# Causal masks of a decoder layer: products of 64x128 tiles for products of 64x64 tiles, clearing moved between engines, all five orders new

## The diff under test

The mask products now write all 128 partitions of a chunk, where each wrote 64. Their stationary operand is a window of 128 columns in a strip of 192, [zero, identity, zero] of 64 columns each, so that the identity lands in the first or the second half of the partitions; a product adds zeros to the other half. Their number, their moving operand and its columns are as before. The identity in bf16 is now made on GpSimd by one memset and one addition in place of one cast. Two of the three clearings of a stack (`blank1`, `blank2`) go from VectorE to GpSimd; `blank1` stands first there, and `zero0` moves behind `rows0`. The norms keep their engines. All five orders change: `x1` and `ctx0` are loaded earlier, `x2` and the rest of the context later, and the products of q, k, v and of the context stand elsewhere between the chunks.

```diff
 SP_ORDER = """
-    wq0 lsr0 square0 x0 wk0 cols0 wv0 x1 wx0 small0 x2 spread0.2 spread0 spread0.4 spread0.5 spread0.3 spread0.1
-    ctx2 ctx1 spread1 spread1.2 x3 spread1.5 spread1.1 spread1.4 spread1.3 wo0 res0 ctx0 wxv0 shift0 spread2.1
...
+    square0 lsr0 wq0 x0 x1 cols0 wk0 wx0 small0 wv0 ctx0 spread0 spread0.2 spread0.4 spread0.5 spread0.1 spread0.3
+    x2 spread1 x3 spread1.2 spread1.4 spread1.5 spread1.1 spread1.3 ctx3 wxv0 wo0 shift0 spread2.1 spread2 spread2.2
...
 PE_ORDER = """
-    lsr0 fold0 bias0 q0 k0 wx0 v0 q1 k1 v1 S0.2 S0 k2 S0.4 S0.3 q2 S0.1 S0.5 k3 S1.2 S1 S1.4 S1.3 c0 T0.2 T0 S1.1
-    T0.3 kx0 S1.5 T0.4 PV0 T0.1 T0.5 q3 S2.2 S2 PV0.1 S2.3 v2 S2.4 T1.2 v3 T1 S2.1 vx0 S2.5 z0 T1.3 T1.4 PV1 T1.5
...
+    lsr0 fold0 bias0 q0 k0 wx0 q1 v0 k1 kx0 S0.2 S0 v1 S0.3 S0.4 k2 S0.1 S0.5 q2 S1.2 S1 q3 S1.4 S1.3 c0 T0.2 T0
+    S1.1 T0.3 vx0 S1.5 T0.4 PV0 T0.1 T0.5 k3 S2.2 S2 PV0.1 S2.3 T1.2 T1 T1.3 v2 S2.1 S2.4 z0 S2.5 T1.4 vx1 T1.1 T1.5
...
 DVE_ORDER = """
-    blank1 blank0 lsrc0 folded0 biasc0 weight0.1 weight0.2 qlo0 klo0 bvrep0 blank2 wxc0 qlo1 max0.2 max0 klo1 max0.4
...
+    blank0 lsrc0 folded0 biasc0 weight0.1 bvrep0 qlo0 klo0 weight0.2 wxc0 qlo1 max0.2 max0 klo1 max0.3 max0.4 max0.1
...
 POOL_ORDER = """
-    zero0 rows1 xlo0 rows0 xlo1 consts0 xlo2 xlo3 zrow0 rows2 resc0 dev0 resc1 dev1 resc2 dev0.1 dev2 half0 delta0
...
+    blank1 rows1 xlo0 rows0 zero0 xlo1 consts0 blank2 xlo2 zrow0 xlo3 rows2 resc0 half0 dev0 resc1 resc2 dev1 dev0.1
...
-        identb = sb("identb", [P, P], BF16)
+        ident_wide = sb("ident_wide", [P, 3, EDGE], BF16)
...
             def causal_mask(c, target, mask, first):
 
+                columns_of = ident_wide[:].rearrange("p a e -> p (a e)")
                 for quarter in range(2):
                     for half in range(2):
                         r = slice(64 * half, 64 * half + 64)
-                        o = target[64 * quarter:64 * quarter + 64, half * 512:(half + 1) * 512]
                         n, at_b = (4, EDGE * quarter) if c in NARROW else (2, first + EDGE * quarter)
-                        o = o.rearrange("p (n w) -> p n w", n=n)[:, :, at_b:at_b + EDGE]
-                        last = nc.tensor.matmul(o, identb[r, 64 * half:64 * half + 64], mask[r, 0:n, :],
+                        o = target[:, half * 512:(half + 1) * 512].rearrange("p (n w) -> p n w", n=n)[:, :, at_b:at_b + EDGE]
+                        at_i = EDGE * (1 - quarter)
+                        last = nc.tensor.matmul(o, columns_of[r, at_i:at_i + P], mask[r, 0:n, :],
                                                 start=False, stop=True, skip_group_check=True)
...
+                link(nc.gpsimd.memset(ident_wide[:], 0.0))
                 pool.wait_ge(loaded["loaded_square"], 16)
-                nc.gpsimd.tensor_copy(identb[:], ident).then_inc(consts_ready, 1)
+                nc.gpsimd.tensor_tensor(ident_wide[:, 1], ident[:, 0:EDGE], ident[:, EDGE:P], ALU.add).then_inc(consts_ready, 1)
```

More of the change, by code:

```diff
@@ L34 @@
 SP_ORDER = """
-    wq0 lsr0 square0 x0 wk0 cols0 wv0 x1 wx0 small0 x2 spread0.2 spread0 spread0.4 spread0.5 spread0.3 spread0.1
-    ctx2 ctx1 spread1 spread1.2 x3 spread1.5 spread1.1 spread1.4 spread1.3 wo0 res0 ctx0 wxv0 shift0 spread2.1
-    spread2.5 spread2.2 spread2.3 spread2 spread2.4 ctx3 spread3.5 res1 shift1 spread3.2 res2 spread3.3 res3
-    spread3.1 wf0 spread3 spread3.4 shift2 shift3 store0 store0.1 store1 store1.1 store2 store2.1 store3 store3.1
+    square0 lsr0 wq0 x0 x1 cols0 wk0 wx0 small0 wv0 ctx0 spread0 spread0.2 spread0.4 spread0.5 spread0.1 spread0.3
@@ L39 @@
+    x2 spread1 x3 spread1.2 spread1.4 spread1.5 spread1.1 spread1.3 ctx3 wxv0 wo0 shift0 spread2.1 spread2 spread2.2
+    spread2.4 spread2.3 spread2.5 res0 wf0 ctx2 shift1 spread3.5 ctx1 spread3.3 res1 res2 spread3 spread3.1
+    spread3.4 res3 spread3.2 shift2 shift3 store0 store0.1 store1 store1.1 store2.1 store2 store3 store3.1
 """
 PE_ORDER = """
-    lsr0 fold0 bias0 q0 k0 wx0 v0 q1 k1 v1 S0.2 S0 k2 S0.4 S0.3 q2 S0.1 S0.5 k3 S1.2 S1 S1.4 S1.3 c0 T0.2 T0 S1.1
-    T0.3 kx0 S1.5 T0.4 PV0 T0.1 T0.5 q3 S2.2 S2 PV0.1 S2.3 v2 S2.4 T1.2 v3 T1 S2.1 vx0 S2.5 z0 T1.3 T1.4 PV1 T1.5
@@ L43 @@
-    T1.1 kx1 S3.2 S3 PV1.1 T2.2 xt0 T2 S3.3 kx2 S3.4 sc0 S3.1 S3.5 z1 T2.3 T2.4 PV2 T2.1 T2.5 vx1 g0 PV2.1 T3.2 xt1
-    zz0 T3 sc1 z2 kx3 T3.3 vx2 PV3 T3.4 g1 T3.1 zz1 T3.5 xt2 PV3.1 xx0 vx3 sc2 z3 kf0 g2 rf0 zz2 xt3 xx1 sc3 vf0 xx2
-    g3 kf1 zz3 rf1 kf2 vf1 xx3 rf2 vf2 kf3 rf3 vf3
+    lsr0 fold0 bias0 q0 k0 wx0 q1 v0 k1 kx0 S0.2 S0 v1 S0.3 S0.4 k2 S0.1 S0.5 q2 S1.2 S1 q3 S1.4 S1.3 c0 T0.2 T0
+    S1.1 T0.3 vx0 S1.5 T0.4 PV0 T0.1 T0.5 k3 S2.2 S2 PV0.1 S2.3 T1.2 T1 T1.3 v2 S2.1 S2.4 z0 S2.5 T1.4 vx1 T1.1 T1.5
@@ L46 @@
+    PV1 vx2 PV1.1 T2.2 S3.2 vx3 T2 z1 T2.3 xt0 T2.4 S3 sc0 T2.1 S3.3 kx1 S3.4 xt1 S3.1 PV2 T2.5 S3.5 g0 sc1 PV2.1
+    zz0 kx2 v3 z2 T3.2 g1 T3.3 T3 kx3 zz1 xx0 xt2 T3.4 T3.1 PV3 T3.5 sc2 PV3.1 kf0 z3 xx1 g2 rf0 zz2 vf0 xt3 sc3 kf1
+    xx2 g3 zz3 rf1 kf2 vf1 xx3 rf2 vf2 kf3 rf3 vf3
 """
 ACT_ORDER = """
-    xhi0 qhi0 xhi1 khi0 qhi1 xhi2 vpad0 khi1 xhi3 khi2 vpad1 qhi2 exp0.2 exp0 exp0.3 khi3 exp0.4 exp0.1 exp0.5 kxc0
-    qhi3 exp1.2 exp1 vpad2 vpad3 exp1.3 exp1.4 vxc0 exp1.5 exp1.1 exp2.2 kxc1 exp2 xtc0 kxc2 aexp0 exp2.3 exp2.4
@@ L50 @@
-    anrm0 exp2.1 exp2.5 vxc1 gc0 xtc1 exp3 exp3.2 aexp1 exp3.3 anrm1 kxc3 vxc2 gc1 exp3.4 exp3.1 exp3.5 xtc2 xxc0
-    aexp2 vxc3 anrm2 gc2 relu0 sq0 tanh0 xtc3 xxc1 aexp3 anrm3 xxc2 gc3 relu1 sq1 relu2 tanh1 xxc3 sq2 tanh2 relu3
-    sq3 tanh3 norm0.2 norm1.2 norm2.2 norm3.2
+    xhi0 xhi1 qhi0 khi0 qhi1 kxc0 khi1 xhi2 vpad0 xhi3 vpad1 qhi2 khi2 exp0.2 exp0 exp0.3 qhi3 exp0.4 exp0.1 exp0.5
+    vxc0 khi3 exp1.2 exp1 exp1.3 exp1.4 vpad2 exp1.1 vxc1 exp1.5 exp2.2 vxc2 exp2 vxc3 exp2.3 xtc0 exp2.4 exp2.1
@@ L53 @@
+    aexp0 xtc1 anrm0 kxc1 exp2.5 gc0 aexp1 anrm1 exp3.2 gc1 kxc2 vpad3 exp3.3 exp3 kxc3 xxc0 exp3.4 xtc2 exp3.1
+    exp3.5 aexp2 anrm2 relu0 xxc1 gc2 sq0 tanh0 xtc3 aexp3 anrm3 xxc2 gc3 relu1 sq1 relu2 tanh1 sq2 xxc3 norm0.2
+    tanh2 relu3 sq3 tanh3 norm1.2 norm2.2 norm3.2
 """
 DVE_ORDER = """
-    blank1 blank0 lsrc0 folded0 biasc0 weight0.1 weight0.2 qlo0 klo0 bvrep0 blank2 wxc0 qlo1 max0.2 max0 klo1 max0.4
-    max0.3 max0.1 max0.5 turn0 max1.2 max1 max1.4 max1.3 klo2 qlo2 cc0 max1.1 max1.5 klo3 turn1 out0 max2.2 max2
@@ new lines @@
+    max0.5 turn0 max1.2 max1 max1.4 max1.3 qlo2 klo2 max1.1 cc0 max1.5 qlo3 turn1 out0 max2.2 max2 max2.3 klo3
+    out0.1 max2.1 max2.4 max2.5 turn2 res0 out1 out1.1 max3.2 norm0 res1 max3 smax0 norm1 max3.3 max3.4 srec0 max3.1
+    out2 max3.5 smax1 turn3 out2.1 srec1 ress0 res2 norm0.1 norm2 ress1 mixk0 out3 smax2 out3.1 srec2 norm1.1 mixr0
+    res3 mixk1 norm3 ress2 gate0 smax3 norm2.1 srec3 mixr1 stat0 mixk2 ress3 mixr2 norm3.1 gate1 move0.2 mixk3 mixr3
+    gate2 stat1 stat2 gate3 move1.2 move2.2 stat3 move3.2
@@ L61 @@
 """
 POOL_ORDER = """
-    zero0 rows1 xlo0 rows0 xlo1 consts0 xlo2 xlo3 zrow0 rows2 resc0 dev0 resc1 dev1 resc2 dev0.1 dev2 half0 delta0
-    resc3 dev1.1 dev3 dev2.1 delta1 delta2 sum0 dev3.1 delta3 sum1 sum2 dev0.2 dev1.2 sum3 dev2.2 dev3.2
+    blank1 rows1 xlo0 rows0 zero0 xlo1 consts0 blank2 xlo2 zrow0 xlo3 rows2 resc0 half0 dev0 resc1 resc2 dev1 dev0.1
+    dev2 resc3 delta0 dev1.1 delta1 dev3 dev2.1 sum0 delta2 dev0.2 dev3.1 delta3 sum1 sum2 dev1.2 dev2.2 sum3 dev3.2
 """
```

## The program it belongs to

```python
q = split_heads(x @ Wq.T + bq); k = split_heads(x @ Wk.T + bk); v = split_heads(x @ Wv.T + bv)
q_lr = einsum('bhtd,hdr->bhtr', q, Wq_lsr); k_lr = einsum('bhtd,hdr->bhtr', k, Wk_lsr)
scores = einsum('bhir,bhjr->bhij', q_lr, k_lr) / sqrt(32)
scores = where(triu(ones, k=1), -inf, scores)
y = (softmax(scores) @ v) @ Wo.T + bo
x = layernorm(x + y)
x = layernorm(x + cross_attention(x, ctx, mask))      # softmax over 120 keys, then keys masked to 0
x = layernorm(x + sigmoid(xr @ W_r.T) * (square(relu(xk @ W_k.T)) @ W_v.T))   # xr, xk: x mixed with its left neighbour
```

## The kernel as it stood

| | |
|---|---|
| timed, three runs | 152.09, 155.82, 155.82 us |
| profiled execution | 152.42 us, span of the slowest core 150.6 us |
| spans of the eight cores | 147.2 to 150.6 us |
| TensorE busy | 128.6 us (85%), 1150 products |
| VectorE busy | 106.9 us (71%) |
| ScalarE busy | 60.7 us (40%) |
| GpSimd busy | 39.0 us (26%) |
| chain that ended last | TensorE 71%, VectorE 13%, DMA 4%, ScalarE 3%, issue 3%, GpSimd 2% |
| mask products on that chain | 6% |
| stack memsets on that chain | 5% |

### One profiled run, no edit

One profiled execution on the slowest core, in us unless ns is written; L12 is line 12 of the kernel. 1 busy time (PEld: TensorE's weight loads), 2 busy tenths in 40 slices (PEclk: granted clock), 3 DMA queues, 4 the chain that ended last, 5 costly groups with the idle time before them and its releaser, 6 DMA issues.

```text
span 150.6 us, 3086 instructions; the slowest of 8 cores (147.2 to 150.6 us)
## 1 busy us (share of the span) xinstructions
PE 128.6 (85%) x1150; PEld 100.9 (67%) x1150; DVE 106.9 (71%) x221; ACT 60.7 (40%) x113; POOL 39.0 (26%) x62
## 2 busy tenths in 40 slices
PE   0337996999799999999999999999999989999700
PEld 0237996888457677876768776876678768887500
DVE  5757359597974548966887984776688689959530
ACT  3010326105054280255544283754643654251382
POOL 5360274170030000002200050133082046243460
PEclk9999999999995599999999999999999999999975
DMA  4793088839565045891000000000000000000044
GB/s 107 198 276 101 15 333 229 326 102 214 167 223 174 4 122 164 233 264 70 4 0 4 0 4 4 0 2 7 0 0 0 0 4 0 0 0 0 0 139 139
DMA packets 9087, 13.67 MB, mean 91 GB/s; under 512 B 1844, under 2 KB 3513, under 8 KB 9049
## 3 DMA queue, kind: packets, MB, share of 16 engines
q1 hardware_dynamic: 8881, 13.09, 28.3%
q0 software_dynamic: 192, 0.39, 1.0%
HBM read 6.07 MB, written 1.05 MB: 47 GB/s over the span
## 4 chain that ended last, share of the span: by engine, by line
PE 71%; DVE 13%; DMA 4%; ACT 3%; issue 3%; POOL 2%; SPq 1%; ACTq 0%; DVEq 0%
PE ps_wide L509 15%; PE ps_m L475 9%; PE ps_m L556 8%; PE ps_m L450 6%; PE ps_wide L522 6%; PE ps_m L467 5%; DVE stack L687 5%; PE ps_m L459 3%; PE ps_m L582 3%; PE ps_m L592 3%; DMA square<-in_squares 3%; PE ps_m L613 3%; PE ps_m L624 2%; DVE turned_in L1004 2%; PE ps_m L602 2%
## 5 line engine op out<-in xcount | busy, mean ns | idle before, releaser
L912 DVE TENSOR_REDUCE row_max<-ps_wide 128x4 fp32r<-128x1024 f32 (+1 forms) x24 | 28.5, 1220 | 11.6 <-PE ps_wide L522 11.5
L760 ACT ACTIVATE p<-ps_wide 128x1024 f32<-128x1024 f32 x24 | 23.7, 1023 | 30.7 <-PE ps_wide L522 30.6
L509 PE MATMUL ps_wide<-stack 63*128 63x128 f32 (+3 forms) x256 | 27.7, 316 | 1.3 <-DVE row_max L912 1.0
L509 PEld LDWEIGHTS ps_wide<-stack 63*128 63x128 f32 (+1 forms) x256 | 18.6, 193 | 9.2 <-issue 4.0
L1060 POOL TENSOR_TENSOR rstd<-var,neg_half 128x2 f32<-128x2 f32 x12 | 9.0, 750 | 61.1 <-DVE var L955 61.1
L475 PE MATMUL ps_m<-w_whole,turned_in 128*128 128x256 f32 x64 | 15.4, 384 | 0.0
L556 PE MATMUL ps_m<-p,v_pad 128*32 128x256 f32 (+1 forms) x256 | 13.3, 354 | 0.0
L475 PEld LDWEIGHTS ps_m<-w_whole,turned_in 128*128 128x128 f32 x64 | 11.7, 190 | 1.6
L687 DVE MEMSET stack<- 128x4096 f32 x3 | 10.4, 3472 | 3.3 <-PEq L1138 1.7
L556 PEld LDWEIGHTS ps_m<-p,v_pad 128*32 128x32 f32 x256 | 7.6, 116 | 4.7 <-issue 1.8
L932 DVE STREAM_TRANSPOSE yu<-ps_m 128x512 f32<-128x512 f32 x8 | 5.7, 715 | 5.6 <-PE ps_m L556 5.5
(11 more groups left out here) (112 smaller groups left out, 256.1 us busy)
## 6 DMA issues: line engine op xcount, KB each, us to landing
stack<-parts SPq DMA_DIRECT2D x24, 256.0 KB, 2.9
x_in<-in_x_turned SPq DMA_DIRECT2D x4, 256.0 KB, 4.7
stream<-in_x SPq DMA_DIRECT2D x4, 256.0 KB, 3.3
out_x<-stream SPq DMA_DIRECT2D x8, 128.0 KB, 1.8
p<-in_weights SPq DMA_DIRECT2D x3, 256.0 KB, 6.2
w_whole<-in_weights SPq DMA_DIRECT2D x1, 768.0 KB, 7.2
p<-in_weights SPq DMA_DIRECT2D x1, 512.0 KB, 7.6
w_whole<-in_weights SPq DMA_DIRECT2D x1, 512.0 KB, 6.8
```

The lines of the kernel that those rows point to most:

```text
L509: nc.tensor.matmul(target[:, at_h:at_h + width], stack[slot_of(n)][r0:r0 + rows_n, left, h // 2, rows_at:rows_at + P], stack[slot_of(n)][r ...
L760: nc.scalar.activation(p[:, c, :], wide_of("T", n, c)[:], ACT.Exp).then_inc(exp_done[c], 1)
L912: nc.vector.tensor_reduce(at[:, :, j0:j0 + nj, tile], wide_of("S", n, c)[:].rearrange("p (g j w) -> p g j w", j=nj, g=2), AX_X, ALU.max, n ...
```

## Forecast, written ahead of the run

TensorE was taken to bound the kernel once started, busy without a gap from 50 to 110 us. Start 3.5 us and masks 1.5 us, together 5 us off 152.1 us, less 1 us for later waits: 148 us, between 144 and 152.5.

## Measured

The kernel now needs 4.8% less time.

| | before | after |
|---|---|---|
| timed, median (lowest to highest) | 154.95 us (152.09 to 155.82, 4 runs) | 145.75 us (145.56 to 146.13, 4 runs) |
| ratio of undisturbed runs | | 0.9524, 95% interval 0.9414 to 0.9635 |
| profiled execution, span of the slowest core | 152.42 us, 150.6 us | 145.7 us, 143.9 us |
| TensorE busy, slowest core | 128.6 us (85%) | 123.3 us (86%) |

The account below looks back on a forecast made before the run.

Parts of the forecast that it names:

- VectorE's clearing held TensorE back at the start: Start: two of three stack clearings move to GpSimd; fold begins some 2.5 us earlier, later wait goes; about 3.5 us together.
- GpSimd clears a stack in 3.9 us: Start: estimate of GpSimd's time per stack, from its clearing of 1,536 columns in 1.45 us.
- the masks give 1.5 us: Mask products on TensorE: giving them the scores' tile shape was counted as saving 1.5 us over 32 wide and 16 narrow groups.
- a bound of 2.5 us: Mask products: what all 48 groups give back if the fixed cost per group goes with the change of shape.
- their fixed part: Mask products: some 0.12 us per group of four that does not depend on the columns.
- the new orders give nothing: Changed instruction orders of the engines: counted at nothing in the forecast time.
- the other side: Strongest slower case, 155.5 us: mask groups cost 3.4 us more, GpSimd's clearing delays constants and x; slower by over 2%: 0.11.
- later waits take 1 us back: After the start and masks: later waits that fill in were counted as taking 1 us off the 5 us gain.

## Afterwards

### Why the prediction was right in its direction and range, and which of its steps were not

The kernel went from 152.1 us (its fastest run) to 145.75 us, by 4.8% in undisturbed runs; I had said 148 us, 144 to 152.5. The main cause is TensorE, which sets the end: it starts its score chunks about 5 us earlier, since VectorE clears one stack ahead of the fold of the query weights instead of two, and none ahead of the folded cross weights; and each chunk is shorter, since masks and scores now have one tile shape. An undisturbed core here is one at full clock until the last stretch and without a long wait of its own. By such cores the span falls from 147.2 to 137.9 us, 9.3 us, in these parts, each added in turn to the kernel before: the new masks alone 3.8 us (to 143.4 us), then the two clearings on GpSimd 3.8 us (to 139.6 us), then the new orders 1.7 us. With only the masks undone in the finished kernel an undisturbed core ends at 142.0 us, with only the clearing undone at 144.0 us. The slowest cores of the two profiles went from 150.6 to 143.9 us, 6.7 us: 3.4 us of half clock in the middle went away, and some 6 us came in on one core, most of them by the collision told below.

- **That VectorE's clearing held TensorE back at the start.** Right, and too small. I counted 3.5 us. The fold of the query weights starts at 5.6 to 6.7 us instead of 9.88 us, 3.2 to 4.3 us earlier and not 2.5, and the wait of 1.3 us behind the later clearing is gone. (TensorE did not wait there for the folded cross weights themselves, as I had read it, but for the PSUM bank that VectorE's copy of them sets free.) The clearing is worth 3.8 us in the old orders and 6.1 us in the new ones, so its price depends on what stands behind it.
- **That GpSimd clears a stack in 3.9 us.** It took 3.52 us, next to VectorE's 3.47 us.
- **That the masks give 1.5 us.** The term that was most out of size: 4.1 us between the undisturbed cores of two kernels, 4.2 us between their times (145.3 us with the old masks, 141.07 us with the new ones, both with the collision below taken out). I had priced the mask products by their own rows, 0.18 and 0.23 us, and put a bound of 2.5 us on them because all their fixed part could do was vanish. But the change of shape was also paid by the scores. Before, a wide chunk (scores and masks, from its start to the next start) took 0.61 us and a narrow one 0.83 us, whatever stood behind. Now a wide one takes 0.44 us with another chunk behind it and 0.54 us with a product of another shape behind it; a narrow one 0.65 and 0.81 us. So going over to a product of another shape costs 0.10 us behind a wide chunk and 0.16 us behind a narrow one, and before, every chunk paid for such changes. Part of it shows in the next scores' row: four products in 0.24 us instead of 0.43 us. The Trainium skill's page "TensorEngine Tiling (Array Packing)", under Key Properties, says that a change of tiling mode drains the engine; these rows agree. What part of it is the array running empty, and what part weights that cannot be loaded ahead, no run here separates.
- **That the new orders give nothing.** They give 1.7 us on an undisturbed core once GpSimd does the clearing, and cost 0.6 us while VectorE does it (144.0 against 143.4 us, both with the new masks). So their worth lies in making use of the moved clearing. In the old orders TensorE waited 1.0 to 1.4 us on five of eight cores for the third sequence's low half of x, which GpSimd made only behind its second clearing. That is the delay of the later tiles of x that I had put on the other side, and the new orders take it out. They also take out the wait for the first sequence's row maxima, 1.0 us in the kernel before and 1.3 us with the new masks, though one of 0.9 us for later maxima comes in near 50 us. Behind the old waits seven of eight cores of the kernel before ran at half clock for 6.8 us (3.4 us of time), where the new orders show one stretch of 3.4 us on each of two cores. That these waits bring the clock down is not shown: with the new masks and the moved clearing in the old orders all eight cores had them, and six kept the full clock.
- **That later waits take 1 us back.** They took 4.7 us, in one place I had not named. The slowest core of the changed kernel, 143.9 us against 138 us, differs in the main by one instruction: VectorE's copy of the high half of the value weights took 3.79 us instead of 0.41 to 0.58 us, because it started together with GpSimd's 3.52 us memset and ended 0.3 us behind it. TensorE waited 3.0 us ahead of the value product and then ran at half clock for 3.4 us. Whether a core is caught depends on which of the two instructions starts first; on the eight cores the copy started between 1.4 us ahead of the memset and together with it, and one to three cores are slow in every run. With GpSimd's memset made to wait for the splits of both weights, and nothing else changed, the kernel took 141.07 us and all cores of the profiled run ended within 1.1 us. The Trainium skill's page "SBUF — State Buffer", under Who interferes with whom, says that VectorE in a 2-port mode and GpSimd take a shared pair of ports as an exclusive lock, the loser waiting for the whole instruction. The rows agree, also in what they leave alone: the subtraction behind the copy, with two operands, took its usual 0.69 us under the memset on four other cores. The copy of the high half of the key weights was stretched too, on every core of the changed kernel, to 1.1 to 2.4 us from 0.42 us, beside GpSimd's smaller work near 10 us; TensorE was busy then and waited at most 0.2 us for it.

That 148 us came near was in part luck, by errors of both signs: the masks, the start and the orders gave more than I had counted, and the collision took part of it back.

### What to carry to other kernels

Price a small product by the time from the start of the group ahead of it to the start of the group behind it, not by its own row: a change of tile shape is paid on both sides. Here it was worth it to widen the stationary operand of a few tiny products from 64 to 128 columns, half of them zeros, to avoid the change (a wide chunk went from 0.61 to 0.44 us). When work moves from VectorE to GpSimd, list the single-input VectorE copies it can now run beside, and order the two with a semaphore if the copy is on the critical path. With a metric that takes the slowest of eight cores, look at every core's span before reading the slowest one's chain: a collision on one core looks there like a rule. And when work moves to another engine, set the orders anew: the new orders gave 1.7 us behind the move and cost 0.6 us without it.

### What the runs showed of the hardware

- A 128x512 float32 copy on VectorE that started 0 to 0.6 us behind the start of a 128x4096 memset on GpSimd ended 0.3 us behind the memset's end, seven times out of seven: 3.20 to 3.79 us instead of 0.42 us. A copy that was a little earlier took 0.48 us.
- Four bf16 mask products of 64x128 tiles between score products of the same shape cost less than four of 64x64 tiles with the same moving operand: the chunk around them takes 0.44 us instead of 0.61 us.
- All seven cores whose TensorE waited 2.7 to 3.1 us for that copy (one in the changed kernel, six with the old masks put back) ran at half clock for 3.4 us right behind it. Behind waits of 0.3 to 1.7 us there were half-clock stretches of 3.4 to 10.2 us on some cores and none on others of the same run.
